# Opening of a two-layer LSTM and Fourier kernel: x(0) ahead of the bias, 512 KB transfers of w, and all products of x(0) with gate C ahead of those of x(1)

**Trace summary.** How to read it: one execution, slowest core, us unless ns; L and a number is a source line. 1 busy time by engine, 2 the same in 40 slices (tenths; PEclk the granted TensorE clock), 3 DMA queues, 4 the chain that set the end, 5 groups by cost and what they waited for, 6 DMA issues and landing times.

```text
span 210.3 us, 2756 instructions; the slowest of 8 cores (208.6 to 210.3 us)
## 1 busy us (share of the span) xinstructions
PE 201.9 (96%) x918; PEld 167.0 (79%) x918; DVE 151.9 (72%) x338; ACT 93.3 (44%) x155; POOL 33.9 (16%) x56
## 2 busy tenths in 40 slices
PE   7799999999999999999999999999999999999990
PEld 4578888888889888888888888888888888888880
DVE  3587489979993997998943999179970588135984
ACT  3786698525766203547006451064313551136060
POOL 4201000501001140000400044001610023001274
PEclk9999999999999999999999999999999999999997
DMA  5999999800220023530342132513334011310015
GB/s 132 243 371 326 321 330 358 296 14 3 75 75 0 3 84 99 166 100 2 103 137 62 50 117 87 139 60 98 105 112 140 0 51 50 104 49 0 0 40 210
DMA packets 18320, 24.78 MB, mean 118 GB/s; under 512 B 2041, under 2 KB 11001, under 8 KB 18050
## 3 DMA queue, kind: packets, MB, share of 16 engines
q1 hardware_dynamic: 18002, 24.20, 35.9%
q10 hardware_dynamic: 304, 0.41, 0.6%
HBM read 18.04 MB, written 6.55 MB: 117 GB/s over the span
## 4 chain that ended last, share of the span: by engine, by line
PE 92%; POOL 2%; DMA 2%; ACT 1%; DVE 1%; issue 1%; POOLq 0%; ACTq 0%; DVEq 0%
PE psum L537 85%; POOL y_late L1482 2%; DMA bias_row<-gate_bias 2%; PE psum L506 1%; PE psum L671 1%; PE psum L668 1%; PE psum L669 1%; PE psum L735 1%; PE psum L697 0%; PE psum L695 0%; PE psum L696 0%; PE psum L514 0%; DVE w_lo_c L1132 0%; DVE bias_split L1332 0%; ACT y_late L944 0%
## 5 line engine op out<-in xcount | busy, mean ns | idle before, releaser
L1123 DVE TENSOR_TENSOR left_lo<-xn,left_hi 128x512 fp32r<-128x512 f32 x5 | 3.5, 691 | 21.2 <-ACT left_hi L852 21.2
L1463 POOL TENSOR_TENSOR h_rstd<-h_ve,minus_half 128x1 f32<-128x1 f32 x8 | 5.3, 664 | 81.9 <-DVE h_ve L1081 81.9
L1463 POOL TENSOR_TENSOR x_rstd<-x_ve,minus_half 128x1 f32<-128x1 f32 x16 | 12.1, 756 | 36.0 <-DVE x_ve L1081 36.0
L877 ACT ACTIVATE gate_c<-psum 128x512 f32<-128x512 f32 x8 | 4.8, 602 | 29.3 <-PE psum L537 29.2
L889 ACT COPY psum<-bias_all 128x512 f32<-128x512 f32 x28 | 16.6, 593 | 0.7
L537 PE MATMUL psum<-u_hi,left_lo 128*128 128x512 f32 x56 | 15.3, 389 | 0.0
L537 PE MATMUL psum<-u_hi,left_hi 128*128 128x512 f32 x56 | 15.3, 389 | 0.0
L537 PE MATMUL psum<-u_lo,left_hi 128*128 128x512 f32 x56 | 15.0, 389 | 0.0
L877 ACT ACTIVATE gate_io<-psum 128x512 f32<-128x512 f32 x16 | 9.5, 594 | 12.0 <-PE psum L537 12.0
L537 PE MATMUL psum<-w_hi,left_hi 128*128 128x512 f32 x52 | 14.6, 393 | 0.0
L537 PE MATMUL psum<-w_hi,left_lo 128*128 128x512 f32 x52 | 14.4, 389 | 0.0
(11 more groups left out here) (198 smaller groups left out, 510.6 us busy)
## 6 DMA issues: line engine op xcount, KB each, us to landing
w_lo_raw<-w SPq DMA_DIRECT2D x4, 512.0 KB, 10.2
u_lo_raw<-u SPq DMA_DIRECT2D x4, 512.0 KB, 16.3
stage<-spectrum SPq DMA_DIRECT2D x2, 1024.0 KB, 19.8
blocks_x<-xn SPq DMA_DIRECT2D x7, 256.0 KB, 2.0
x<-blocks_x SPq DMA_DIRECT2D x28, 64.0 KB, 2.0
blocks_x<-gate_f SPq DMA_DIRECT2D x5, 256.0 KB, 2.0
xn<-blocks_x SPq DMA_DIRECT2D x20, 64.0 KB, 2.1
blocks_h<-gate_io SPq DMA_DIRECT2D x5, 256.0 KB, 2.0
```

Of the source, the lines that this page charges most:

```text
L877: act.activation({C: gate_c, I: gate_io, F: gate_f, O: gate_io}[g][:], psum[:, bank_of(t, g), :], ACT.Tanh if g == C else ACT.Sigmoid).the ...
L1123: dve.tensor_sub(*lo_views(input_lo[t], input_hi[t], "x", t)).then_inc(x_lo_ready, 1)
L1463: pool.tensor_tensor(r[:, t, :], ve[:, t, :], minus_half[:], ALU.pow).then_inc(ready, 1)
```

**Timings so far.**

| What | Value |
|---|---|
| time, median of 3 runs | 212.34 us (211.88 to 212.93) |
| the profiled execution's own time | 212.45 us |
| its span, slowest core (all cores) | 210.3 us (208.6 to 210.3) |
| PE busy | 201.9 us (96% of the span) |
| DVE, ACT, POOL busy | 151.9, 93.3, 33.9 us |
| share of the chain of work that ended last, PE | 92% |
| granted TensorE clock, mean of this core | 0.994 |

**Task.**

```python
# x: (8, 1024, 512) f32; w, u: (512, 2048); gates i, f, o, c
def block(x, w, u, bias, w_freq, ffn_bias):
    x_proj = einsum('sbi,ih->sbh', layernorm(x), w) + bias
    def step(h, c, xp_t):                      # eight steps, one after another
        g = xp_t + h @ u
        i, f, o = split(sigmoid(g[:, :3 * H])) ; cand = tanh(g[:, 3 * H:])
        c = f * c + i * cand
        h = o * tanh(c)
        return h, c
    x = x + layernorm(hs)                      # hs: the h of all steps
    y = real(ifft(fft(layernorm(x)) @ w_freq))
    return x + layernorm(y + ffn_bias)
```

**Patch.**

- Order of loads: x(0), then gate C of w in two transfers of 512 KB (four of 256 KB before), then x(1); gate I likewise in two transfers. The splits of gates C and I stay in four pieces.
- DVE normalizes x(0) without the subtraction of the bias ahead of it; POOL subtracts the bias, after the `rstd` of x(0).
- PE turns x(0) ahead of the bias spread, with 10 blank products ahead of it in place of 8; two later blank products are gone. The bias is spread by matmul into the banks of step 1 for C, I and O as well (7 matmuls in place of 4), and ACT's three copies there are gone.
- PE does all 12 products of x(0) with gate C, with the spreads of O and F and the turning of x(1) among them, and then the 12 of x(1). ACT and DVE follow that order.

```diff
--- before.py
+++ after.py
@@ -84,9 +84,9 @@
     def seed_count(t, g):
 
         assert t > 0
-        if g in (C, I) and t > 1:
-            return 1 if t == 2 else t - 1
-        return t
+        if g == F:
+            return t
+        return t - 1 if g == O or t == 2 else t - 2
 
 
     W_GATES = [C, I, O, F]
@@ -99,6 +99,10 @@
             return [slice(k, k + 1) for k in range(KC)]
         return [slice(0, 2), slice(2, 4)]
 
+    def transfers(load):
+
+        return [slice(0, 2), slice(2, 4)]
+
     def split_count(load, piece):
 
         return sum(len(pieces(l)) for l in WEIGHTS[:WEIGHTS.index(load)]) + piece + 1
@@ -127,7 +131,8 @@
         psum = ctx.enter_context(nc.psum_tensor("psum", [P, 8, 512], F32))
         SPREAD_ORDER = (C, I, O, F)
         HI_ROWS, LO_ROWS = slice(0, 4), slice(32, 36)
-        SPREAD_BANK = {C: F, I: Y_BANK, O: X2_BANK, F: O}
+        SPREAD_BANKS = {C: (F, C), I: (Y_BANK, I), O: (X2_BANK, O), F: (H_BANK,)}
+        SPREADS = sum(len(banks) for banks in SPREAD_BANKS.values())
         M_BANKS = (X_BANK, X2_BANK, Y_BANK, H_BANK)
 
         ident = sb("ident", [P, P])
@@ -255,9 +260,9 @@
 
         bias_loaded = sem("bias_loaded")
         x_loaded = [sem(f"x_loaded{t}") for t in range(T)]
-        first_loaded = [sem(f"first_loaded{k}") for k in range(KC)]
+        first_loaded = [sem(f"first_loaded{k}") for k in range(len(transfers(WEIGHTS[0])))]
         weight_loaded = {(load, n): sem(f"loaded_{load[0]}{load[1]}_{n}") for load in WEIGHTS[1:]
-                         for n in range(len(pieces(load)))}
+                         for n in range(len(transfers(load)))}
         spectrum_loaded = [sem(f"spectrum_loaded{r}") for r in range(2)]
         basis_hi_loaded = sem("basis_hi_loaded")
         basis_lo_loaded = sem("basis_lo_loaded")
@@ -315,7 +320,6 @@
         x_hi_ready = sem("x_hi_ready")
         x_lo_ready = sem("x_lo_ready")
         x_done = sem("x_done")
-        banks_opened = sem("banks_opened")
         seeded = {bank: sem(f"seeded{bank}") for bank in (C, I, F, O, X2_BANK, Y_BANK)}
         gate_done = sem("gate_done")
         gate_read = {g: sem(f"gate_read{g}") for g in (C, I, F, O)}
@@ -374,7 +378,7 @@
 
             return 2 * (t - 3) + 1 if t in (4, 5) else t
 
-        WARM_PRODUCTS = 7
+        WARM_PRODUCTS = 9
 
         G_ORDER = (2, 0, 1, 3)
 
@@ -386,10 +390,9 @@
 
         def wait_loaded(eng, load, piece):
 
-            if load == WEIGHTS[0]:
-                eng.wait_ge(first_loaded[piece], 16)
-            else:
-                eng.wait_ge(weight_loaded[load, piece], 16)
+            rows = pieces(load)[piece]
+            n = next(n for n, ks in enumerate(transfers(load)) if ks.start <= rows.start < ks.stop)
+            eng.wait_ge(first_loaded[n] if load == WEIGHTS[0] else weight_loaded[load, n], 16)
 
         def by_quarter(row):
 
@@ -422,18 +425,17 @@
 
             def load_piece(load, n):
 
-                ks, place = pieces(load)[n], raw_of[load[0]][load[1]]
-                pair = (w if load[0] == "w" else u)[COLUMN_OF_GATE[load[1]], ks.start // 2]
-                source = pair.rearrange("p (k n) -> p k n", k=2)[:, ks.start % 2:ks.start % 2 + ks.stop - ks.start, :]
+                ks, place = transfers(load)[n], raw_of[load[0]][load[1]]
+                source = (w if load[0] == "w" else u)[COLUMN_OF_GATE[load[1]], n].rearrange("p (k n) -> p k n", k=2)
                 loaded = first_loaded[n] if load == WEIGHTS[0] else weight_loaded[load, n]
                 sp.dma_start(place[:, ks, :], source).then_inc(loaded, 16)
 
             def load(load):
-                for n in range(len(pieces(load))):
+                for n in range(len(transfers(load))):
                     load_piece(load, n)
 
             def load_spectrum(r):
-                sp.wait_ge(bias_spread, len(SPREAD_ORDER))
+                sp.wait_ge(bias_spread, SPREADS)
                 sp.dma_start(stage[r][:], spectrum[r]).then_inc(spectrum_loaded[r], 16)
 
             def store(t):
@@ -444,10 +446,8 @@
                 sp.dma_start(out[t], y_at[t]).then_inc(out_stored[t], 16)
 
             load_x(0)
-            load_piece(("w", C), 0)
+            load(("w", C))
             load_x(1)
-            for n in range(1, KC):
-                load_piece(("w", C), n)
             load(("w", I))
             load_x(2)
             load(("w", O))
@@ -538,9 +538,9 @@
 
             def wait_opened(t, g):
 
-                if t == 0:
+                if t == 1 and g != F:
                     pe.wait_ge(bias_ready, SPREAD_ORDER.index(g) + 1)
-                else:
+                elif t > 0:
                     pe.wait_ge(seeded[bank_of(t, g)], seed_count(t, g))
                 pe.wait_ge(x_hi_ready, t + 1)
 
@@ -606,39 +606,43 @@
                     mm = add_to(bank, lo[:, k, :], w_hi[g][:, k, :])
                 mm.then_inc(x_done, 1)
 
-            def c_products(t, k, last=False):
+            def first_c_products(t, kind, ks, last=False):
 
                 bank = psum[:, bank_of(t, C), :]
-                hi, lo = left_hi[t], left_lo[t]
-                wait_split_hi(("w", C), k)
-                add_to(bank, hi[:, k, :], w_hi[C][:, k, :])
-                pe.wait_ge(x_lo_ready, t + 1)
-                add_to(bank, lo[:, k, :], w_hi[C][:, k, :])
-                wait_split(("w", C), k)
-                return add_to(bank, hi[:, k, :], w_lo[C][:, k, :], last=last and t == 0)
+                left = left_lo[t] if kind == "low x" else left_hi[t]
+                right = w_lo[C] if kind == "low w" else w_hi[C]
+                for k in ks:
+                    if kind == "low w":
+                        wait_split(("w", C), k)
+                    else:
+                        wait_split_hi(("w", C), k)
+                    mm = add_to(bank, left[:, k, :], right[:, k, :], last=last and k == ks[-1])
+                return mm
 
             def first_c_parts():
 
-                pe.wait_ge(bias_ready, SPREAD_ORDER.index(C) + 1)
                 pe.wait_ge(first_half_hi_ready, 1)
                 pe.wait_ge(x_hi_ready, 1)
-                c_products(0, 0)
+                first_c_products(0, "high", [0])
+                first_c_products(0, "low w", [0])
+                first_c_products(0, "high", [1])
+                spread_bias(O)
+                first_c_products(0, "low w", [1])
+                pe.wait_ge(x_lo_ready, 1)
+                first_c_products(0, "low x", [0, 1])
+                spread_bias(F)
+                for k in (2, 3):
+                    first_c_products(0, "high", [k])
+                    first_c_products(0, "low x", [k])
+                first_c_products(0, "low w", [2])
                 turn_x(1)
-                c_products(0, 1)
-                c_products(0, 2)
-                pe.wait_ge(seeded[C], 1)
+                first_c_products(0, "low w", [3], last=True).then_inc(x_done, 1)
+                pe.wait_ge(bias_ready, SPREAD_ORDER.index(C) + 1)
                 pe.wait_ge(x_hi_ready, 2)
-                bank = psum[:, bank_of(1, C), :]
-                for k in range(KC // 2):
-                    add_to(bank, left_hi[1][:, k, :], w_hi[C][:, k, :])
-                for k in range(KC // 2):
-                    add_to(bank, left_hi[1][:, k, :], w_lo[C][:, k, :])
+                first_c_products(1, "high", range(KC))
+                first_c_products(1, "low w", range(KC))
                 pe.wait_ge(x_lo_ready, 2)
-                for k in range(KC // 2):
-                    add_to(bank, left_lo[1][:, k, :], w_hi[C][:, k, :])
-                c_products(1, 2)
-                c_products(0, 3, last=True).then_inc(x_done, 1)
-                c_products(1, 3, last=True).then_inc(x_done, 1)
+                first_c_products(1, "low x", range(KC), last=True).then_inc(x_done, 1)
 
             def h_part(t, g):
 
@@ -731,12 +735,15 @@
 
             def spread_bias(g):
 
-                bank, row = psum[:, SPREAD_BANK[g], :], pick[:, COLUMN_OF_GATE[g], :]
-                pe.matmul(bank, row, bias_split[:], start=True, stop=True).then_inc(bias_spread, 1)
+                for bank in SPREAD_BANKS[g]:
+                    pe.matmul(psum[:, bank, :], pick[:, COLUMN_OF_GATE[g], :], bias_split[:], start=True, stop=True
+                              ).then_inc(bias_spread, 1)
 
             def turn_h(t):
 
                 pe.wait_ge(h_ready, t + 1)
+                if t == 0:
+                    pe.wait_ge(bias_ready, len(SPREAD_ORDER))
                 at_least(pe, h_lo_ready, t)
                 turn(H_BANK, h_tile, h_turned)
 
@@ -759,17 +766,13 @@
             pe.wait_ge(blank_ready, 1)
             blank_products(C)
             fill(WARM_PRODUCTS, H_BANK)
+            pe.wait_ge(ident_ready, 1)
+            turn_first_x()
             pe.wait_ge(pick_ready, 1)
             pe.wait_ge(bias_hi_ready, 2)
             pe.wait_ge(bias_lo_ready, 1)
             spread_bias(C)
             spread_bias(I)
-            fill(1, H_BANK)
```

(47 more changed lines are left out.)

**Outcome.** Run time went up by 0.74%.

| | before | after |
|---|---|---|
| time, median (lowest to highest), 9 runs each | 212.38 us (211.77 to 213.33) | 213.74 us (213.69 to 214.44) |
| ratio after to before, 95% interval | | 1.0074 (1.0055 to 1.0093) |
| spans of the 8 cores, profiled execution | 208.6 to 210.3 us | 210.1 to 211.7 us |
| first product with gate C, median of the cores (range) | 8.35 us (8.05 to 10.07) | 8.90 us (8.54 to 9.91) |
| first product with gate I, median of the cores (range) | 15.54 us (14.98 to 16.72) | 16.95 us (16.27 to 17.63) |

The kernel became 1.4 us slower. The last three rows, read from the timelines of all eight cores, say where: behind the first product with gate I nothing changed (13 of the 16 cores lie at 187.45 to 187.50 us), so the whole loss lies ahead of it, 0.55 us ahead of the first product with gate C and 0.9 us between the two.

The account below looks back on a forecast made before the run. Bound by the amount of PE's work after the opening: gate C's 24 products ending at 15.6 instead of about 16.6 gain 1.0 us, or 0.6 with x(1) late; likeliest 0.9, so 211.4 us, range 210.6 to 212.5.

Parts of the forecast that it names:

- The base of the gain: Opening of the kernel: the first product with gate C would be issued at 9.0 us instead of 10.07.
- x(0) normalized 0.47 us sooner: Opening, on VectorE: without the bias subtraction ahead of it, x(0)'s normalization would come 0.47 us sooner.
- 27 matmuls back to back: Opening, on PE: 24 products and 3 spreads at 0.227 us, plus 0.45 for turning x(1), end at 15.6; gain 1.0.
- x(1) lands late: Opening: x(1) lands near 9.7 behind gate C, first product about 13.3, twelfth's end 16.0; gain then 0.6 us.
- The way to the other side: Opening: PE slow through x(0)'s products, x(1) landing past 10 us, PE idling; 0.5 us later, 212.8 us; slower 0.13.

**Why the prediction was wrong.**

I forecast 211.4 us, 0.9 us faster; the kernel took 213.74, 1.4 us slower than 212.38 and above the range of 210.6 to 212.5.

**The main cause.** The kernel is bound by TensorE's products one after another. That held: from the first product with gate I to the last matmul 187.5 us pass on nearly every core, before and after. The time moved because the opening ends 1.4 us later (first product with gate I at 16.95 us in the median of the cores, 15.54 before). No single part carries it all. Undone one after another, three parts of the change took 1.46 us of mean core span down to 0.22 (0.31 with the executions of single late cores counted in):

- GpSimd's bias subtraction beside VectorE's normalization of x(0), the largest in the spans: the normalization took 1.58 us in place of 0.55 on all eight cores. With the subtraction back on VectorE, behind the normalization, the mean span went from 1.46 to 0.79 us above before (first product with gate I 0.37 us sooner). The long normalization also leaves TensorE without a matmul ahead of x(0)'s turning, for 0.9 to 1.8 us in the kernel after and for at most 1.1 us with the subtraction moved.
- x(1)'s chain, late at two places: its statistics start at 9.2 to 10.6 us (6.0 to 7.5 before), and TensorE turns it only behind x(0)'s products, which becomes the hold once the statistics are early. With both places put early as well the mean span went on to 0.43 above before (0.26 us sooner at gate I). With the subtraction moved, the load and the statistics early alone, or the turning early alone, brought the first product with gate I no sooner. With only the load of x(1) moved forward in the changed kernel, it came at 15.94 to 16.62 us on the four cores at the full pace from the first product on, and at 17.64 to 18.22 on the other four, where products ran 0.43 us apart at first; the mean span gained 0.1 us.
- Three bias matmuls among x(0)'s products, which the kernel before did not have there. With these left out too, 0.22 above before (0.52 us sooner at gate I). Two of the three stood ahead of the first product in the kernel before, so leaving them out takes away more than the change had added.

The two measures share the loss out differently, and the parts were undone in one order only, so the sizes are good to a few tenths. What is left, 0.2 us, matches a first product that is still 0.2 us later than before (8.57 against 8.35); its cause was not tested. A candidate is the larger first transfer, for which ScalarE waited 0.95 to 3.29 us in the kernel after, with x(0)'s cast behind both casts of w.

**The base of the gain: this step failed first.** I took the first product from 10.07 to 9.0 us and called that a gain of about 1 us. 10.07 is the profiled slowest core, on which TensorE's matmuls ran 0.43 us apart until then; seven neighbours issued the first product at 8.05 to 9.66, and the median of all eight is 8.35. The 9.0 came out (8.90 in the median, 8.93 on the slowest core), with some luck, since x(0)'s normalization, which was to bring it, ended later and not sooner; and on a typical core it is a loss of 0.55 us. From slowest core to slowest core the first product did come 1.1 us sooner, and the whole miss then lies in the stretch behind it: forecast 6.6 us, measured 8.35 there (6.65 before).

**x(0) normalized 0.47 us sooner.** This did not happen. The normalization began at 5.2 to 5.8 us (5.5 to 6.6 before) but ended at 6.8 to 7.4 (6.1 to 7.1 before). I had looked at VectorE's queue being relieved and not at the engine to which the work went. Where GpSimd's subtraction was recorded 0.04 us behind the normalization's start, VectorE ended 0.29 us after GpSimd; on two cores of another run, where it began 0.16 and 0.21 us behind, VectorE took its 0.55 us and GpSimd's grew by 0.2 to 0.3. The Trainium skill ("SBUF — State Buffer", section "Who interferes with whom") says that VectorE in its two-port modes, which a `tensor_scalar` can enter where its operands allow it, contends with GpSimd for a shared pair of ports, and that whichever issues first has the pair for its whole instruction while the other "fully blocks". The trace agrees that one of the two is held up. It does not agree on which: by the recorded starts VectorE was first, by 0.04 us, and it is VectorE that was held up. Whether the normalization ran in such a mode no run here shows.

**27 matmuls back to back.** I counted 27 x 0.227 + 0.45 = 6.6 us from the first product to gate I; it took 7.8 in the median and 8.35 on the slowest core. The count of matmuls was right and the assumption of no gaps was not: TensorE waits for x(1)'s normalization, then again for its cast, with one product to fill the time. The kernel before had all of that cast covered by products of x(0), because x(1) was turned behind the first three of them.

**x(1) lands late: right in kind, too small.** I gave its chain 3.6 us, from landing at 9.7 to the first product at 13.3. On the slowest core it landed at 10.25 and took 4.2 us. Of the 0.6 us more, 0.3 are the rstd, which took 0.87 us beside VectorE's work (0.55 before); the rest sits in no single row. On seven of the eight cores the turning began within 0.1 us of the normalization's end, so x(0)'s products did not hold it up. I treated this as a discount on the gain of 1.0, where it was one part of the loss.

**The way to the other side** that I named had two conditions, and the price put on it, 0.5 us, was too small. The second, x(1) landing past 10 us so that TensorE idles ahead of x(1)'s products, held on the slowest core (10.25 us). The first, a slow pace of TensorE through x(0)'s products, is part of the spread between cores and not of the shift. On the profiled slowest core after, products ran 0.23 us apart from 8.93 on. On one other core they were 0.42 us apart up to 10.4, and its first product came at 9.59; before, two of eight cores began like that. On one core of the kernel with only the bias subtraction moved back, it followed 2.03 us of idle and made that core 2 us later than the next; with only the load of x(1) moved forward it showed on four of eight cores.

**What to carry to other kernels.**

Read the stage that a change touches on every core before taking a base from it: the page shows the slowest core, and its delay may be that core's alone. When work is batched by operand (all of x(0), then all of x(1)), follow the second operand's chain through every engine's fixed order; where it is held at two places, undoing one can show nothing, and only the pair tells. Before an undoing is called void, look at each core: a gain on half of them can be hidden by a lower TensorE clock on the others. Work moved off a busy engine is not free if the engine that takes it disturbs the first one: look at the durations of the neighbours, not only at the queue.

**What the runs showed of the hardware.**

- A 128x512 normalization on VectorE took 1.58 us beside a 4x512 subtraction on GpSimd of 1.25 us, and 0.55 us without it, on all eight cores; with starts 0.16 and 0.21 us apart instead of 0.04, the subtraction grew instead, to 1.51 and 1.46 us. GpSimd's 128x1 rstd of x(1) took 0.86 to 0.87 us beside a VectorE subtraction of two SBUF operands and 0.55 in the kernel before; there the rstd of x(0) took 0.98 to 1.03 us on the three cores where VectorE's bias subtraction had started before it, and 0.56 on the five where the rstd had started first.
- After 2.03 us without a matmul the granted TensorE clock was 0.55 in the next 2 us and 0.59 in those behind it, and back at 1.00 from 14 us on. After 1.98 us it read down to 0.50 on a core of another run, and after 1.84 us 0.56 on a core of a third; after waits of 0.6 to 1.8 us in the kernel after it stayed at 1.00. Early in the opening the rows read 1.00 even where matmuls are 0.43 us apart, so there the pace is the safer reading. The Trainium skill ("TensorE: Matmul & The Clock Gate", section "What's actually happening") knows two levels, 1.2 and 2.4 GHz; the matmuls' spacing of 0.42 to 0.43 us against 0.23, a ratio of 1.9, is near that.
